# A two-layer graph-attention kernel: mask and row term of the scores moved from TensorE to VectorE, with new orders, lags and PSUM banks

## The diff under test

The scores' PSUM tile now holds the column term alone. VectorE adds the row term (a value per partition, `f1`) and the mask and writes the sum to SBUF, and ScalarE applies the slope there in place. The same is done in layer 2. `f_rep` gets a second buffer. Bank numbers, the `wait_bank` lists and the order of operations on PE, DVE, ACT and POOL are set anew; of the orders, the parts about the scores on PE and DVE are shown.

```diff
-B_HT = 7
-B_COLS = 7
+B_HT = 5
+B_COLS = 5
 B_ROWS = 4
-B_SCORES = (5, 6)
-B_PROBS = (4, 6)
+B_SCORES = (5, 4)
+B_PROBS = (7, 6)
...
-B_PROBS2 = 7
-B_OUT = 5
-B_HIDDEN = 6
-B_FFN = 5
-B_GATHER = (5, 7)
-B_LAST = 4
+B_PROBS2 = 4
+B_OUT = 7
+B_HIDDEN = 7
+B_FFN = 7
+B_GATHER = (5, 6)
+B_LAST = 6
...
-        mask_bf = sb("mask_bf", [P, H, P], BF16)
+        mask_bf = sb("mask_bf", [P, P], BF16)
...
-        f_rep = same("f_rep", [P, P])
+        f_rep = two("f_rep", [P, P])
...
+            def score_mask(p, b):
...
+                wait(dve, "scores_done", p, b + 1)
+                wait(dve, "exps_done", p, H * (b + 1), lag=1)
+                for hd in range(H):
+                    f1 = G3[0] + b * 2 * H + hd
+                    last = dve.scalar_tensor_tensor(zt[:, b, hd, :], ps[:, B_SCORES[b], hd * P:(hd + 1) * P], f_rep[p.e][:, f1:f1 + 1],
+                                                    mask_bf[:, :], ALU.add, ALU.add)
+                last.then_inc(S["scores_masked"], 1)
...
+            def score_mask2(p):
+
+                wait(dve, "scores2_done", p)
+                wait(dve, "exps2_done", p, lag=1)
+                for b in range(2):
+                    f1 = G3[0] + b
+                    last = dve.scalar_tensor_tensor(yt[p.e][:, b, :], ps[:, B_SCORES2, b * P:(b + 1) * P], f2_rep[p.e][:, f1:f1 + 1],
+                                                    mask_bf[:, :], ALU.add, ALU.add)
+                last.then_inc(S["scores2_masked"], 1)
...
             def score_leaky(p, b):
-                wait(act, "scores_done", p, b + 1)
-                wait(act, "exps_done", p, H * (b + 1), lag=1)
-                act.activation(zt[:, b, :, :], ps[:, B_SCORES[b], :].rearrange("p (h m) -> p h m", h=H), ACT.Prelu, alpha=0.01)\
-                   .then_inc(S["scores_leaky"], 1)
+                wait(act, "scores_masked", p, b + 1)
+                act.activation(zt[:, b, :, :], zt[:, b, :, :], ACT.Prelu, alpha=0.01).then_inc(S["scores_leaky"], 1)
...
             def scores(p, b):
...
                 wait(pe, "rows_third", p)
                 if b == 0:
-                    wait_bank(p, ("gd_lo", 1, 4), ("y_ready", 1, 3), ("scores_leaky", 1, 1))
+                    wait_bank(p, ("cols_copied", 1, 0))
                 if b == 1:
-                    wait_bank(p, ("at_lo", 2, 1), ("hidden_ready", 2, 3))
-                f1, f2 = b * 2 * H, b * 2 * H + H
-                mm(ps[:, B_SCORES[b], :], ident_bf[:, :], mask_bf[:, :, :].rearrange("p h m -> p (h m)"), True, False)
-                mm(ps[:, B_SCORES[b], :], f_parts[p.e][:, :], rowsel[:, f1:f1 + H, :].rearrange("p h m -> p (h m)"), False, False)
+                    wait_bank(p, ("probs2_copied", 1, 3), ("rows_rest", 1, 0))
+                f2 = b * 2 * H + H
                 for hd in range(H):
-                    last = mm(ps[:, B_SCORES[b], hd * P:(hd + 1) * P], rowsel[:, f2 + hd, :], f_parts[p.e][:, :], False, hd == H - 1)
+                    last = mm(ps[:, B_SCORES[b], hd * P:(hd + 1) * P], rowsel[:, f2 + hd, :], f_parts[p.e][:, :], True, True)
                 last.then_inc(S["scores_done"], 1)
...
             def scores2(p):
...
-                mm(ps[:, B_SCORES2, 0:2 * P], ident_bf[:, :], mask_bf[:, 0:2, :].rearrange("p b m -> p (b m)"), True, False)
-                mm(ps[:, B_SCORES2, 0:2 * P], g_parts[p.e][:, :], rowsel[:, 0:2, :].rearrange("p b m -> p (b m)"), False, False)
                 for b in range(2):
-                    last = mm(ps[:, B_SCORES2, b * P:(b + 1) * P], rowsel[:, 2 + b, :], g_parts[p.e][:, :], False, b == 1)
+                    last = mm(ps[:, B_SCORES2, b * P:(b + 1) * P], rowsel[:, 2 + b, :], g_parts[p.e][:, :], True, True)
...
             def ffn_out(p):
...
-                wait_bank(p, ("out_elu", 1, 0))
+                wait_bank(p, ("hidden_ready", 2, 0))
...
             def one(pairs):
+                if p := pairs[3]:
+                    score_mask(p, 0)
+                if p := pairs[4]:
+                    gh_low(p, 0)
+                    at_low(p, 1)
...
+                if p := pairs[4]:
+                    gh_low(p, 1)
+                if p := pairs[3]:
+                    score_mask(p, 1)
+                    soft_max(p, 0)
...
+                if p := pairs[4]:
+                    elu(p, 0)
+                if p := pairs[5]:
+                    score_mask2(p)
...
             def one(pairs):
...
+                if p := pairs[1]:
+                    scores(p, 0)
+                if p := pairs[6]:
+                    last_product(p, 1, 1)
+                if p := pairs[1]:
+                    scores(p, 1)
...
+                if p := pairs[3]:
+                    scores2(p)
```

More of the change, by code:

```diff
@@ L422, in one @@
             def one(pairs):
[L423 to L431, removed]
                 if p := pairs[5]:
-                    rstd3(p)
+                    scale2(p)
                 if p := pairs[3]:
@@ L439, in one @@
                     h2_low(p, 2)
+                if p := pairs[4]:
+                    out_less(p)
+                if p := pairs[5]:
+                    rstd3(p)
+                if p := pairs[3]:
+                    h2_low(p, 3)
+                if p := pairs[0]:
+                    rstd1(p)
                 if (p := pairs[2]) and p.is_first():
                     out_low()
+                if p := pairs[5]:
+                    h3_low(p)
                 if p := pairs[1]:
                     h_low(p)
-                if p := pairs[3]:
-                    h2_low(p, 3)
                 if p := pairs[5]:
                     add_bias(p)
-                    h3_low(p)
-                if p := pairs[0]:
-                    rstd1(p)
+                if p := pairs[1]:
+                    soft(p, 0)
+                if p := pairs[2]:
+                    elu_less(p, 0)
+                if (p := pairs[2]) and p.is_first():
+                    out_scores_low()
+                if p := pairs[4]:
+                    add_beta(p)
+                if p := pairs[2]:
+                    h2_low(p, 0)
+                    elu_less(p, 1)
                 if p := pairs[4]:
@@ L453, in one @@
                 if p := pairs[2]:
[L454 to L462, removed]
+                    elu_less(p, 2)
+                    h2_low(p, 1)
             steps(one)
@@ L479, in _ @@
             dve.memset(f_rep[0][:, :], 0.0)
+            dve.memset(f_rep[1][:, :], 0.0)
             dve.memset(f2_rep[0][:, :], 0.0)
@@ L620, in elu @@
                 dve.scalar_tensor_tensor(h2v[i][:, :], h2e[i][:, :], 0.0, ps[:, B_H2[u], :], ALU.min, ALU.max).then_inc(S["heads_elu"], 1)
+            def score_mask(p, b):
+                if p.is_first() and b == 0:
+                    dve.wait_ge(mask_ready, 1)
+                wait(dve, "scores_done", p, b + 1)
[5 more added lines that the diff above has]
+                last.then_inc(S["scores_masked"], 1)
             def soft_max(p, b):
@@ L724, in one @@
             def one(pairs):
-                if p := pairs[6]:
[L726 to L730, removed]
+                if p := pairs[5]:
+                    elu(p, 3)
+                if (p := pairs[0]) and p.is_first():
+                    adj_cast()
+                if p := pairs[7]:
+                    norm3_stats(p)
+                    norm3_var(p)
+                if p := pairs[2]:
+                    norm1_stats(p)
+                if (p := pairs[5]) and p.is_first():
+                    deg_weights()
+                if (p := pairs[4]) and p.is_first():
+                    out_dots(3)
+                if p := pairs[2]:
+                    norm1_var(p)
+                if p := pairs[6]:
+                    out_elu(p)
+                if p := pairs[3]:
+                    score_mask(p, 0)
                 if p := pairs[4]:
                     gh_low(p, 0)
-                if (p := pairs[3]) and p.is_first():
-                    degree()
+                    at_low(p, 1)
+                if (p := pairs[2]) and p.is_first():
+                    selectors()
                 if p := pairs[4]:
@@ L750, in one @@
                     wh2_scores(p, 1)
[L751 to L754, removed]
+                if p := pairs[4]:
+                    gh_low(p, 2)
                 if (p := pairs[2]) and p.is_first():
-                    heads_dots(1)
+                    heads_dots(2)
+                if p := pairs[4]:
+                    gh_low(p, 3)
+                if p := pairs[5]:
+                    g_first(p)
+                if (p := pairs[1]) and p.is_first():
+                    degree()
+                if (p := pairs[0]) and p.is_first():
+                    adj_rows()
+                if (p := pairs[2]) and p.is_first():
+                    heads_dots(3)
+                if p := pairs[5]:
+                    g_less_first(p)
+                if p := pairs[7]:
+                    gd_low(p, 0)
                 if (p := pairs[3]) and p.is_first():
                     heads_low()
```

(272 more changed lines are left out.)

23 lines of the change are left out of this document (10 added, 13 removed).

## What the kernel has to compute

```python
def _gat_heads(x, adj, W, a):          # x: [64,128,F]; 4 heads, then again with 1 head on 4*256 features
    Wh = jnp.einsum('bnf,hfo->bhno', x, W)
    f1 = jnp.einsum('bhno,ho->bhn', Wh, a[:, :O])
    f2 = jnp.einsum('bhno,ho->bhn', Wh, a[:, O:])
    e = f1[:, :, :, None] + f2[:, :, None, :]
    e = jnp.where(e > 0, e, LEAKY_ALPHA * e)
    e = jnp.where(adj[None, None] > 0, e, NEG_INF)
    attn = jax.nn.softmax(e, axis=-1)
    return jnp.einsum('bhnm,bhmo->bhno', attn, Wh)
...
    h = jax.nn.elu(_gat_heads(enc_inputs, adj, W_heads, a_heads))
    h = jnp.transpose(h, (0, 2, 1, 3)).reshape(B, N, -1)
    out = jax.nn.elu(_gat_heads(h, adj, W_out[None], a_out[None])[:, 0])
    ffn = jnp.maximum(out @ w1 + b1, 0.0) @ w2 + b2
    y = ffn + out                       # then layer norm, gamma, beta, residual
...
    out = deg[None, :, None] * (mi + b) + jnp.einsum('ij,bjo->bio', a, mj)   # last layer
```

## The kernel as it stood

| what | before |
|---|---|
| median of 3 runs | 944.58 us (944.06 to 945.94) |
| the profiled execution's own time | 944.19 us |
| its span in the profile | 942.4 us |
| TensorE matmul (PE) busy | 895.0 us, 95% of the span |
| VectorE (DVE) busy | 625.6 us, 66% |
| ScalarE (ACT) busy | 685.1 us, 73% |
| GpSimd (POOL) busy | 664.3 us, 70% |
| chain of waits that ended last | PE 80%, DVE 9%, issue 5%, ACT 4% |

### One profiled run, no edit

How to read it: one execution, slowest core, us unless ns; L and a number is a source line. 1 busy time by engine, 2 the same in 40 slices (tenths; PEclk the granted TensorE clock), 3 DMA queues, 4 the chain that set the end, 5 groups by cost and what they waited for, 6 DMA issues and landing times.

```text
span 942.4 us, 20097 instructions
## 1 busy us (share of the span) xinstructions
PE 895.0 (95%) x6634; PEld 833.8 (88%) x6665; DVE 625.6 (66%) x1518; ACT 685.1 (73%) x1767; POOL 664.3 (70%) x914
## 2 busy tenths in 40 slices
PE   2799999999999999999999999999999999999985
PEld 1699999999999999999999999999999999999964
DVE  5767766666776666677666677666667766666642
ACT  3787777777777777777777777777777777777641
POOL 3566777776777777767787676777767677776752
PEclk9799999999999999999999999999999999999997
DMA  8000011111011111001111100111110111100000
GB/s 272 22 11 19 7 35 34 35 35 35 1 35 35 34 35 34 31 5 35 35 34 35 34 13 24 35 34 34 35 35 2 35 35 34 35 23 24 12 13 23
DMA packets 30135, 31.51 MB, mean 33 GB/s; under 512 B 1856, under 2 KB 28992, under 8 KB 30032
## 3 DMA queue, kind: packets, MB, share of 16 engines
q1 hardware_dynamic: 29776, 29.63, 10.0%
q0 software_dynamic: 256, 0.59, 0.3%
HBM read 21.82 MB, written 8.39 MB: 32 GB/s over the span
## 4 chain that ended last, share of the span: by engine, by line
PE 80%; DVE 9%; issue 5%; ACT 4%; DMA 1%; POOL 0%; SPq 0%; POOLq 0%; DVEq 0%; ACTq 0%
PE ps L1107 73%; DVE f_parts L573 4%; DVE gh_lo L561 3%; PE ps L1228 3%; ACT lend L902 3%; PE ps L1284 1%; PE ps L1181 1%; DMA lend<-in_L_gnn_a_heads 1%; DVE b_mv L555 1%; PE ps L1252 1%; ACT f_parts L914 1%; DVE res L477 0%; PE ps L1235 0%; ACT lend L891 0%; ACT wo_hi L846 0%
## 5 line engine op out<-in xcount | busy, mean ns | idle before, releaser
L355 POOL TENSOR_TENSOR h_lo<-h2v,h_hi 128x512 fp32r<-128x512 f32 x128 | 166.3, 1300 | 64.9 <-ACT h_hi L928 64.9
L1107 PE MATMUL ps<-gh_hi,wh_hi 128*128 128x256 f32 x512 | 156.9, 306 | 8.0 <-DVE gh_lo L561 8.0
L361 POOL TENSOR_SCALAR h2e<-h2e 128x512 f32<-128x512 f32 x128 | 95.9, 750 | 95.3 <-ACT h2e L878 95.3
L1107 PE MATMUL ps<-wo_hi,h_hi 128*128 128x258 f32 x512 | 161.7, 316 | 0.0
L1107 PE MATMUL ps<-wo_hi,h_lo 128*128 128x258 f32 x512 | 145.5, 284 | 0.0
L1107 PE MATMUL ps<-wo_lo,h_hi 128*128 128x258 f32 x512 | 145.2, 284 | 0.0
L1107 PE MATMUL ps<-gh_lo,wh_hi 128*128 128x256 f32 x512 | 142.9, 279 | 0.0
L1107 PE MATMUL ps<-gh_hi,wh_lo 128*128 128x256 f32 x512 | 142.5, 278 | 0.0
L1107 PEld LDWEIGHTS ps<-gh_hi,wh_hi 128*128 128x128 f32 x512 | 96.5, 188 | 14.3 <-DVE gh_lo L561 12.5
L620 DVE SCALAR_TENSOR_TENSOR h2v<-h2e,ps 128x512 f32<-128x512 f32 x128 | 84.6, 680 | 25.2 <-POOL h2e L361 24.7
L1107 PEld LDWEIGHTS ps<-wo_hi,h_hi 128*128 128x128 f32 x512 | 96.9, 189 | 4.9 <-POOL h_lo L355 0.4
(11 more groups left out here) (152 smaller groups left out, 2728.2 us busy)
## 6 DMA issues: line engine op xcount, KB each, us to landing
xa<-in_x SPq DMA_DIRECT2D x32, 256.0 KB, 2.9
xr<-in_x SPq DMA_DIRECT2D x32, 256.0 KB, 3.1
out<-res SPq DMA_DIRECT2D x32, 256.0 KB, 2.2
lend<-in_L_gnn_W_heads SPq DMA_DIRECT2D x4, 256.0 KB, 5.6
lend<-in_L_gnn_a_heads SPq DMA_DIRECT2D x4, 256.0 KB, 7.6
wo<-in_L_gnn_W_out SPq DMA_DIRECT2D x1, 1024.0 KB, 9.9
l1w_sb<-in_L_gnn_W SPq DMA_DIRECT2D x1, 512.0 KB, 10.3
w_sb<-in_L_gnn_w SPq DMA_DIRECT2D x2, 256.0 KB, 8.4
```

The lines of the kernel that those rows point to most:

```text
L355: pool.tensor_tensor(h2_lo[:, u, :, :].rearrange("p c n -> p (c n)"), h2v[u % 2][:, :], h2_hi[:, u, :, :].rearrange("p c n -> p (c n)").bi ...
L361: pool.tensor_scalar(h2e[u % 2][:, :], h2e[u % 2][:, :], 1.0, -1.0, ALU.mult, ALU.add).then_inc(S["heads_less"], 1)
L1107: return pe.matmul(out_, lhs, rhs, start=start, stop=stop)
```

## A guess before measuring

The prediction took TensorE to bound the steady part, busy 197.84 of 200 us. Its terms summed as 944.6 - 34 (products) + 8 (waits) = 918 us, range 906 to 942.

## Measured

Faster: a run takes 3.5% less time than it did.

The changed kernel takes 911.82 us (median of 4 runs, 908.97 to 914.26) against 944.93 us before (median of 4 runs): a ratio of 0.9648, 95% interval 0.9617 to 0.968, or 33.1 us saved. One execution of a kernel further down, of 1052.75 us, was in a slower state of the chip, with a lower granted clock, and is not in its kernel's median.

A forecast was written before the change was run, and what follows sets the result against it.

The forecast's parts named there:

- The products are worth 1.06 us a pair, 34 us, all of it on the path.: TensorE, steady part: six products fewer per pair save 1.06 us, over 32 pairs 34 us, as PE hardly waits.
- VectorE takes 2.9 us more a pair and has room.: VectorE: ten 128x128 additions out of PSUM, about 2.9 us a pair, 19.1 to 22.0 of a 26.7 us period.
- Waits of TensorE grow by 0.25 us a pair, 8 us in all.: TensorE: additions between scores and softmax on VectorE, over 80% busy in fixed order, may lengthen PE's small wait.
- a slower outcome possible, 955 us by 1.4 us of waits a pair: TensorE: shared bank 7 and late-freed scores' banks cause waits; slower if over 1.1 us a pair; chance slower 0.16.
- Fill and drain stay nearly the same.: Pipeline start and end: nearly as many steps as before, so no time was added or taken for them.
- the first and third term: In the forecast sum: 34 us saved by products leaving TensorE, and 8 us lost to TensorE's longer waits.

The follow-up runs named there:

- a kernel further down: The changed kernel without VectorE's ten additions, mask and row term left out, ScalarE reading the column term from PSUM, one ScalarE operation moved: 1036.56 us, ratio 1.0969.

## Looking back

### Why the prediction was right

The forecast was 918 us with a range of 906 to 942, and 911.8 us was measured. **The main cause is the one that was named: TensorE bounds the kernel, and the six products of a pair that form the mask and row term were taken off it.** With them issued again in the changed kernel, all else kept, it took 937.35 us instead of 911.82: they account for 25.5 of the 33.1 us saved. The other 7.6 us come with the new orders, lags and banks, net of VectorE's additions; the forecast had given no term to such a gain.

- *The products are worth 1.06 us a pair, 34 us, all of it on the path.* The price was right: from start to start they measure 1.13 us. That all of it comes back was too much. Taken out of the old order with nothing in their place they gave 29.7 us (944.93 to 915.2), and in the new order 25.5. In the new order the other 0.3 us a pair turned into a wait of TensorE for the elu of the second layer. It was late because VectorE, in its fixed order, first waited for a load of x, for 0.7 us a pair (17.9 us in 26 waits between 100 and 830 us). With the elu moved ahead of the statistics that need the load, the kernel took 906.03 us, TensorE was busy for all of 200 us in the steady part, and the period fell from 26.53 to 26.16 us, 1.16 below that of the kernel with the products issued again.
- *VectorE takes 2.9 us more a pair and has room.* It takes 2.8 us a pair, stands at 79% in the steady part, and its additions hardly ever wait for scores (0.3 us in 256 of them).
- *Waits of TensorE grow by 0.25 us a pair, 8 us in all.* The size is near what was found (34 less 25.5), and that is luck: the reason given for it, additions between scores and softmax on a busy engine, was not what held the changed kernel, but one operation behind a load. The new orders and banks kept the additions from costing more. With the same additions set into the old order, in the one placement tried, the kernel took 970.66 us, 55.5 us more than the old order with neither products nor additions. TensorE then waited 0.8 us a pair for a copy that stood on ScalarE behind a slope that waited for the additions, and 0.3 us for additions to free a bank. Over 32 pairs these are some 35 of the 55.5 us; the rest was not traced. The forecast held a slower outcome possible, 955 us by 1.4 us of waits a pair, through bank 7 and through scores' banks that come free late. Of these only the smaller wait is of that kind. In the kernel before, 5.4 us lie between layer 2's score products (497.8 us) and the output product that needs their softmax (503.2 us); in the changed one 10.2 us do (482.9 to 493.1 us), and the additions fit between.
- *Fill and drain stay nearly the same.* They cost some 6 us more: the steady period fell by 1.22 us, 39 us over 32 pairs, of which 33.1 arrived. In the profiles the first output comes 2.8 us later, and the last five pairs gain 1.1 us instead of 6. Why was not tested.
- *Missing: the gain of the orders, lags and banks.* With every product and every addition in it, the changed kernel took 937.35 us against 944.93 before. Its period is 27.32 us against 27.75, and a wait of TensorE for `gh_lo`, 0.24 us a pair before, is gone. This is most of the 6 us by which the forecast was too high, for its net of the first and third term, 34 - 8 = 26 us, is what the products measure with their waits, 25.5 us.

That PE's busy time fell by just the 34.0 us forecast is no proof of the term: it fell by 26.9 us between the kernel with the products put back and the changed one (887.9 to 861.0), and by the other 7.1 us between the kernel before and the one with the products put back, which has the same products. The ends of matmuls are modelled in this profile, so part of a short wait can count as busy.

What stays open: how much the additions cost in the new order against none at all. The two kernels that were to show it also let ScalarE free the scores' banks, and TensorE then waited 2.8 us a pair for that (1045.5 us with the old products, 1036.6 us without). Open too is how the 7.6 us divide between orders, lags and banks.

### What to carry to other kernels

Work taken off the engine that bounds a pipeline comes back at its start-to-start price only until the next wait shows, so look for the wait that the removed work was hiding. Work moved to an engine with room is cheap only if that engine's order, and the order of those who read its result, leaves time for it: here the same additions went with 912 us in one set of orders and banks and with 971 us in another. An operation that waits for a load doesn't belong in front of one that the bounding engine waits for.

### What the runs showed of the hardware beside that

Single operations of VectorE changed their price, some up and some down, by where they met GpSimd. Two groups, before and then after (busy, mean ns):

```profile
L686 DVE TENSOR_TENSOR lend<-lend,xb 128x512 f32<-128x512 f32 x32 | 21.9, 685 | 0.2 <-POOL lend L373 0.2
L573 DVE CAST f_parts<-f_rest 64x128 bf16<-64x128 f32 x32 | 37.2, 1163 | 1.0
...
L708 DVE TENSOR_TENSOR lend<-lend,xb 128x512 f32<-128x512 f32 x32 | 39.4, 1232 | 3.5 <-POOL lend L373 3.5
L573 DVE CAST f_parts<-f_rest 64x128 bf16<-64x128 f32 x32 | 7.7, 241 | 1.1
```

The residual's sum (the first of each two) went from 685 to 1232 ns, the cast from 1163 to 241. In one step of the changed kernel,

```profile
519.09 1.04 POOL L380 TENSOR_TENSOR lend<-lend,zr 128x512 f32<-128x512 f32 x1
519.37 1.30 DVE L708 TENSOR_TENSOR lend<-lend,xb 128x512 f32<-128x512 f32 x1
520.08 1.76 POOL L355 TENSOR_TENSOR h_lo<-h2v,h_hi 128x512 fp32r<-128x512 f32 x1
```

the residual's sum starts while the GpSimd product runs, and takes 1.30 us; the GpSimd subtraction that follows takes 1.76 us, where the next one, at 523.68, takes 1.29. In the kernel before, the cast of 1.33 us (from 492.11) lies over a GpSimd subtraction of 1.30 us (from 492.06), while the residual's sum at 500.52, at its 0.68 us, lies over a GpSimd operation that starts 0.01 us ahead of it and takes 1.17 us where it took 0.62 in the same step. Either side can pay. The Trainium skill, page "SBUF — State Buffer", section "Who interferes with whom", says that a VectorE operation with two inputs in SBUF contends with a GpSimd operation that reads SBUF, that casts can contend too, and that the one which issues first has the shared pair for its whole instruction. The traces fit that in who is stretched, save the last case, where the starts are too close to tell who was first; no run here varied it.
